# First attention: scores made once in rows, summed by the exponential, scaled on GpSimd and transposed by TensorE

## What was changed

- Scores are made once, in rows, with K1 and K2. VectorE takes minus the maximum; ScalarE takes four exponentials per head (one per query block) with that as bias, and each writes its row sums beside the result. VectorE inverts the sums, GpSimd multiplies the rows by them, TensorE transposes the ten causal 128x128 blocks, and VectorE (first four blocks) and ScalarE (the other six) copy them from PSUM.
- Gone are: the column scores, the turned maxima, Q2, the sums by a matrix of ones, GpSimd's additions and the logarithm. The factor 1/8 goes into the Q weights and bias.
- The heads of all batches are one sequence of 128, written out in full, with Q and K projected three heads ahead. The next batch's layer norm, transposes and values are made beside the heads of this one (buffers doubled), and the output projection, in two halves, beside head 1 of the next batch.

The diff, cut to its core (removed functions by their first lines):

```diff
-            def add_probs(i, h):
...
+            def scale_probs(n):
+                pool.wait_ge(inv_ready, n + 1)
+                for qt in range(TT):
+                    part = row_probs[:, n % 2, PROBS_AT[qt]:PROBS_AT[qt] + (qt + 1) * P]
+                    pool.tensor_scalar(part, part, sums_inv[:, n % 2, qt:qt + 1], None, ALU.mult).then_inc(scaled, 1)
...
+            root(0)
+            pool.wait_ge(wts_ld, 16 * 8)
+            add_bias(0)
+            for n, i, h in steps(-1):
+                if is_head(n + 1):
+                    scale_probs(n + 1)
+                if n >= 0 and i + 1 < B:
+                    if h == 2:
+                        root(i + 1)
+                    if h == 8:
+                        add_bias(i + 1)
...
+            def row_max(n):
+                if n >= 2:
+                    dve.wait_ge(exp_ready, TT * (n - 1))
+                for k, blocks in enumerate(ROW_SETS):
+                    dve.wait_ge(rows_psum, len(ROW_SETS) * n + k + 1)
+                    for qt in blocks:
+                        at = ROWS + ROWS_AT[qt]
+                        ins = dve.tensor_reduce(minus_max[:, n % 2, qt:qt + 1], ps[:, at:at + (qt + 1) * P], AX, ALU.max,
+                                                negate=True)
+                    ins.then_inc(max_ready, 1)
+            def take_turned(n):
+                dve.wait_ge(turned_0, n + 1)
+                if n >= SLOTS:
+                    dve.wait_ge(z_psum, (n - SLOTS) // 2 + 1)
+                dve.tensor_copy(probs[:, n % SLOTS, 0:S], ps[:, TURNED:TURNED + S]).then_inc(taken_0, 1)
+            def invert_sums(n):
+                dve.wait_ge(exp_ready, TT * (n + 1))
+                if n >= 2:
+                    dve.wait_ge(scaled, TT * (n - 1))
+                dve.reciprocal(sums_inv[:, n % 2, :], sums[:, n % 2, :]).then_inc(inv_ready, 1)
+            def q_part(m):
+                dve.wait_ge(q_hi, m + 1)
+                lo = Q1[DH0:P, m % SLOTS, :]
+                dve.scalar_tensor_tensor(out=lo, in0=ps[DH0:P, MISC:MISC + S], scalar=bq[DH0:P, m % H:m % H + 1],
                                          in1=lo.bitcast(F32), op0=ALU.add, op1=ALU.subtract).then_inc(q_lo, 1)
+            def k_part(m):
+                dve.wait_ge(k_hi, m + 1)
+                if m >= SLOTS:
+                    dve.wait_ge(rows_psum, len(ROW_SETS) * (m - SLOTS + 1))
+                dve.scalar_tensor_tensor(out=K2[0:DH0, m % SLOTS, :], in0=ps[0:DH0, MISC:MISC + S],
+                                         scalar=bk[0:DH0, m % H:m % H + 1], in1=K1[0:DH0, m % SLOTS, :].bitcast(F32),
                                          op0=ALU.add, op1=ALU.subtract).then_inc(k_lo, 1)
...
+            dve.wait_ge(tables_ready, 3)
+            for u in (1, 3, 5, 7):
+                take_v(0, u)
+            for n, i, h in steps(-LEAD):
+                if is_head(n + 1):
+                    row_max(n + 1)
+                if is_head(n):
+                    take_turned(n)
+                if is_head(n + 1):
+                    invert_sums(n + 1)
+                if h == 1 and n >= H:
+                    add_out(i - 1, 0)
+                if is_head(n + LEAD):
+                    q_part(n + LEAD)
+                    k_part(n + LEAD)
+                if h == 1 and n >= H:
+                    add_out(i - 1, 1)
+                if n >= 0 and i + 1 < B:
+                    if h < len(stages_of_batch):
+                        stages_of_batch[h](i + 1)
+                    if h in (9, 11, 13, 15):
+                        take_v(i + 1, h - 8)
...
+            def exponent(n):
+                if n >= 2:
+                    act.wait_ge(turned_123, n - 1)
+                for k, blocks in enumerate(ROW_SETS):
+                    act.wait_ge(max_ready, len(ROW_SETS) * n + k + 1)
+                    for qt in blocks:
+                        at, to, w = ROWS + ROWS_AT[qt], PROBS_AT[qt], (qt + 1) * P
+                        act.activation(row_probs[:, n % 2, to:to + w], ps[:, at:at + w], ACT.Exp,
+                                       bias=minus_max[:, n % 2, qt:qt + 1],
+                                       accum_out=sums[:, n % 2, qt:qt + 1]).then_inc(exp_ready, 1)
...
-                def max_part(h):
...
-                def recip_part(p):
...
+            def take_turned(n):
+                act.wait_ge(turned_123, n + 1)
+                if n >= SLOTS:
+                    act.wait_ge(z_psum, (n - SLOTS) // 2 + 1)
+                act.activation(probs[:, n % SLOTS, S:CAUSAL], ps[:, TURNED + S:TURNED + CAUSAL], ACT.Copy
+                               ).then_inc(taken_123, 1)
...
+            copy_x(0)
+            copy_ctx(0)
+            for u in (0, 2, 4, 6):
+                take_v(0, u)
+            for n, i, h in steps(-LEAD):
+                if is_head(n + 1):
+                    exponent(n + 1)
+                if is_head(n + LEAD):
+                    q_part(n + LEAD)
+                if is_head(n):
+                    take_turned(n)
+                if pair_of(n) is not None:
+                    take_z(pair_of(n))
+                if n >= 0 and i + 1 < B:
+                    if h == 5:
+                        copy_x(i + 1)
+                    if h == 7:
+                        copy_ctx(i + 1)
+                    if h in (9, 11, 13, 15):
+                        take_v(i + 1, h - 9)
+                if is_head(n + LEAD):
+                    k_part(n + LEAD)
...
-                def turn_max(h):
...
-                def score_cols(h):
...
-                def weigh_ones(p):
...
+            def score_rows(n):
+                pe.wait_ge(q_lo, n + 1)
+                pe.wait_ge(k_lo, n + 1)
+                s, read = n % SLOTS, 0
+                for blocks in ROW_SETS:
+                    read += len(blocks)
+                    if n:
+                        pe.wait_ge(exp_ready, TT * (n - 1) + read)
+                    for qt in blocks:
                         at, w = ROWS + ROWS_AT[qt], (qt + 1) * P
                         made = max(w, 2 * P)
+                        for keys, first in ((K1, True), (K2, False)):
+                            pe.matmul(ps[:, at:at + made], Q1[:, s, qt * P:(qt + 1) * P], keys[:, s, 0:made],
+                                      start=first, stop=False)
                         mm = pe.matmul(ps[:, at + w - P:at + w], identr[:, :], mask_qk[:, :], start=False, stop=True)
+                    mm.then_inc(rows_psum, 1)
+            def turn_probs(n):
+                pe.wait_ge(scaled, TT * (n + 1))
+                if n:
+                    pe.wait_ge(taken_0, n)
+                    pe.wait_ge(taken_123, n)
+                for kbs, signal in (((0,), turned_0), ((1, 3, 2), turned_123)):
+                    for kb in kbs:
+                        for qt in range(kb, TT):
+                            to, at = TURNED + COLS_AT[kb] + (qt - kb) * P, PROBS_AT[qt] + kb * P
+                            mm = pe.transpose(ps[:, to:to + P], row_probs[:, n % 2, at:at + P], ident[:, :])
+                    mm.then_inc(signal, 1)
...
+            def project_out(i, half):
+                pe.wait_ge(z_ready, NPAIR * (i + 1))
+                if half:
+                    pe.wait_ge(x_done, 2 * i + 1)
+                for p in range(NPAIR):
+                    for t in (0, 1):
+                        q0 = (2 * half + t) * P
+                        mm = pe.matmul(ps[:, OUT + t * D:OUT + (t + 1) * D], zT[:, p, q0:q0 + P], wo[:, p, :],
+                                       start=(p == 0 and t == 0), stop=(p == NPAIR - 1 and t == 1))
                 mm.then_inc(out_psum, 1)
+            turn_x(0)
+            turn_ctx(0)
+            pe.wait_ge(ctxT_ready, 1)
+            for u in range(8):
+                if u >= 2:
+                    pe.wait_ge(v_odd if u % 2 else v_even, u // 2)
+                project_v(0, u)
+            for n, i, h in steps(-LEAD):
+                if is_head(n + 1):
+                    score_rows(n + 1)
+                if is_head(n):
+                    turn_probs(n)
+                if h == 1 and n >= H:
+                    project_out(i - 1, 0)
+                if is_head(n + LEAD):
+                    project_q(n + LEAD)
+                if pair_of(n) is not None:
+                    weigh_v(pair_of(n))
+                ahead = n >= 0 and i + 1 < B
+                if ahead and h in (5, 7, 9, 11, 13, 15):
+                    pe.wait_ge(z_ready, (n - 1) // 2)
+                if ahead and h == 5:
+                    turn_x(i + 1)
+                if ahead and h == 7:
+                    turn_ctx(i + 1)
+                if ahead and h >= 9 and h % 2:
+                    pe.wait_ge(ctxT_ready, i + 2)
+                    project_v(i + 1, h - 9)
+                if is_head(n + LEAD):
+                    project_k(n + LEAD)
+                if ahead and h >= 9 and h % 2:
+                    pe.wait_ge(v_even, TT * (i + 1) + (h - 9) // 2 + 1)
```

(151 more changed lines are left out.)

409 lines of the change are left out of this document (64 added, 345 removed).

## The program it belongs to

```python
x = x + _L0_xattn_ref(_layernorm(x), ctx, ctx, W_Q, W_K, W_V, W_O, b_Q, b_K, b_V, b_O)   # the change acts here
x = x + _L0_ffn_ref(_layernorm(x), rhs)
x = x + _L1_xattn_ref(_layernorm(x), ctx, ctx, mask, w_q, w_k, w_v, w_o)
x = x + _L1_ffn_ref(_layernorm(x), ...)

def _L0_xattn_ref(query_input, key_input, value_input, W_Q, W_K, W_V, W_O, b_Q, b_K, b_V, b_O):
    q = jnp.einsum('bpm,hmd->bphd', fp8_round(query_input), fp8_round(W_Q)) + b_Q
    k = jnp.einsum('bpm,hmd->bphd', fp8_round(key_input), fp8_round(W_K)) + b_K
    v = jnp.einsum('bpm,hmd->bphd', fp8_round(value_input), fp8_round(W_V)) + b_V
    scores = jnp.einsum('bqhd,bkhd->bhqk', q, k) / 8.0
    scores = jnp.where(causal, scores, -1000.0)
    z = jnp.einsum('bkhd,bhqk->bqhd', v, softmax(scores))
    return jnp.einsum('bqhd,hdm->bqm', z, W_O) + b_O
```

## The kernel as it stood

| what | us |
|---|---|
| median time of 3 runs (2947.13 to 2953.08) | 2948.32 |
| the profiled execution, its time | 2949.12 |
| the profiled execution, span of its trace | 2947.5 |
| busy in the whole span: TensorE / VectorE / ScalarE / GpSimd | 2503.3 / 1853.9 / 1492.3 / 834.5 |
| window 430 to 530, in the first attention: TensorE / VectorE / ScalarE / GpSimd busy of 100 | 90.19 / 61.55 / 54.04 / 29.66 |
| granted clock of TensorE in that window, as a share of full speed | 0.98 |
| one head's column scores with masks, 472.30 to 474.14 | 1.84 |
| one head's row scores with masks, 474.14 to 475.28 | 1.14 |
| one pair's product of probabilities and values, from 425.19 | 2.38 |
| one projection of K (or Q), from 477.53 | 0.60 |
| the four matmuls that turn the maxima, from 476.84 | 0.40 |
| the sums by a matrix of ones, one pair, 475.82 to 476.91 | 1.09 |
| VectorE, once per batch: statistics, normalising, casts to fp8 (sum of their groups in 300 to 800, over 4) | 10.3 |

### Profiler output for the unedited kernel

One profiled execution on the slowest core, in us unless ns is written; L12 is line 12 of the kernel. 1 busy time (PEld: TensorE's weight loads), 2 busy tenths in 40 slices (PEclk: granted clock), 3 DMA queues, 4 the chain that ended last, 5 costly groups with the idle time before them and its releaser, 6 DMA issues. The chain is left out here.

```text
span 2947.5 us, 48555 instructions
## 1 busy us (share of the span) xinstructions
PE 2503.3 (85%) x16613; PEld 1614.4 (55%) x16613; DVE 1853.9 (63%) x3128; ACT 1492.3 (51%) x2079; POOL 834.5 (28%) x1005
## 2 busy tenths in 40 slices
PE   1899998999989967658999985769999759999998
PEld 0566665666656644423333332335555448888887
DVE  6656556565565538638888864657777446666664
ACT  2646455464554613225777761127666444444443
POOL 2323233232332311111111111111333423444543
PEclk9999999999999977777999996879999869999999
DMA  4000000000000038424333301232222153455542
GB/s 102 15 1 14 0 14 14 0 14 0 7 0 0 1 86 247 156 104 135 109 93 100 109 25 61 70 95 70 77 68 73 32 144 121 150 147 145 142 150 60
DMA packets 178473, 217.59 MB, mean 74 GB/s; under 512 B 45295, under 2 KB 123376, under 8 KB 178320
## 3 DMA queue, kind: packets, MB, share of 16 engines
q1 hardware_dynamic: 162560, 181.16, 20.6%
q0 software_dynamic: 15760, 34.40, 4.8%
HBM read 156.68 MB, written 64.55 MB: 75 GB/s over the span
## 5 line engine op out<-in xcount | busy, mean ns | idle before, releaser
L1088 DVE TENSOR_REDUCE l_maxes<-l_ps 128x2 fp32r<-128x1024 f32 x256 | 311.3, 1222 | 64.8 <-PE l_ps L966 61.5
L328 POOL TENSOR_TENSOR l_added_probs<-l_probs 128x384 f32<-128x384 f32 x128 | 133.3, 1042 | 622.2 <-ACT l_probs L567 622.2
L1141 ACT ACTIVATE l_probs<-l_ps 128x1024 f32<-128x1024 f32 x256 | 258.0, 1022 | 92.2 <-PE l_ps L1005 91.9
L460 DVE TENSOR_REDUCE l_maxes<-l_ps 128x1 fp32r<-128x128 f32 (+3 forms) x512 | 215.0, 482 | 80.2 <-PE l_ps L675 77.3
L1088 DVE TENSOR_REDUCE sa_maxes<-sa_ps 128x2 fp32r<-128x1024 f32 (+3 forms) x256 | 204.1, 821 | 80.4 <-PE sa_ps L974 80.3
L697 PE MATMUL l_ps<-l_Q,l_K 128*128 128x256 f32 (+2 forms) x512 | 204.7, 400 | 8.8 <-DVE l_V L468 6.3
L438 DVE SCALAR_TENSOR_TENSOR l_K<-l_ps,l_bk,l_K 64x512 fp32r<-64x512 f32 x128 | 95.1, 743 | 184.7 <-ACT l_K L541 184.7
L1141 ACT ACTIVATE sa_probs<-sa_ps 128x1024 f32<-128x1024 f32 (+1 forms) x192 | 165.8, 878 | 82.8 <-PE sa_ps L1014 82.8
L567 ACT ACTIVATE l_probs<-l_ps 128x1280 f32<-128x1280 f32 x128 | 157.6, 1231 | 72.7 <-PE l_ps L699 72.7
L560 ACT ACTIVATE l_Q<-l_ps 1x512 fp32r<-1x512 f32 x128 | 74.8, 584 | 204.1 <-PE l_ps L682 204.1
L698 PE MATMUL l_ps<-l_Q,l_K 128*128 128x256 f32 (+2 forms) x512 | 167.6, 327 | 0.0
(11 more groups left out here) (376 smaller groups left out, 6357.6 us busy)
## 6 DMA issues: line engine op xcount, KB each, us to landing
ex_raw<-in_L_ffn_w_dram SPq DMA_DIRECT2D x171, 256.0 KB, 3.6
l_QS<-l_q SPq DMA_DIRECT2D x192, 64.0 KB, 2.2
l_KS<-l_k SPq DMA_DIRECT2D x192, 64.0 KB, 2.2
sa_QS<-sa_q SPq DMA_DIRECT2D x192, 64.0 KB, 2.2
l_v<-kv_V SPq DMA_DIRECT2D x8, 1024.0 KB, 4.3
l_V<-l_v SPq DMA_DIRECT2D x32, 256.0 KB, 2.6
sa_KS<-sa_k SPq DMA_DIRECT2D x192, 32.0 KB, 1.9
X<-in_x_dram SPq DMA_DIRECT2D x8, 512.0 KB, 3.9
```

The costliest lines, as they stand in the source:

```text
L328: pool.tensor_tensor(added, probs[:, s, P:S], probs[:, s, COLS_AT[1]:COLS_AT[1] + S - P], ALU.add).then_inc(add_steps, 1)
L460: ins = dve.tensor_reduce(maxes[:, h % 2, qt:qt + 1], ps[:, at:at + (qt + 1) * P], AX, ALU.max)
L1088: dve.tensor_reduce(self.maxes[:, n % 3, slot:slot + HALF + 1:HALF], ps[:, to:to + 2 * BANK].rearrange("p (e m) -> p e m", e=2)[:, :, off: ...
L1141: act.activation(self.probs[:, n % 4, :, to:to + w], ps[:, at:at + 2 * BANK].rearrange("p (e m) -> p e m", e=2)[:, :, 0:w], ACT.Exp, scale ...
```

## Forecast, written ahead of the run

A loop through the engines' orders was taken as the bound: 6.4 us a head, 102 us for 16, plus unhidden work, 129 to 130 us a batch against 125, 36 us more over eight batches; 2980 us, range 2870 to 3050.

## Measured

The edit cost 1.7% of the run time.

The changed kernel took 3000.44 us (median of 4 runs, 2996.22 to 3002.28) against 2948.16 us before: a ratio of 1.0172, 95% interval 1.0154 to 1.019. It is slower by 52 us. The profiled execution's span is 2997.7 us against 2947.5.

The account below looks back on a forecast made before the run.

Parts of the forecast that it names:

- TensorE saves about 1 us a head: First attention: dropping row-score pass, turned maxima and half the sums, adding ten transposes, saves TensorE about 1 us a head.
- The forecast of 102 left: TensorE's work in a first-attention batch after the change: roughly 102 us, against 125 us a batch before.
- The round's 6.0 us: First attention, per head: maxima, last exponential, Q's split, K's projection and split, next maxima, plus hand-overs, sum to 6.0 us.
- the tail of the exponentials: Link of the per-head loop: ScalarE splits the next Q only behind the last exponential, about 0.6 us.
- The longer steps with a pair's product: First-attention steps where the pair's 2.4 us product delays K: about 6.75 us instead of 6.0.
- The sum per batch: First attention: 102 us for 16 heads plus work the loop does not hide, 129 to 130 us against 125.
- normalising, casts and values: Batch work the loop does not hide: VectorE's 10.3 us of normalising and casts, 4 us of values and copies.
- The output projection: Batch work the loop does not hide: some 13 of the output projection's 15 us.
- The size, 32 us forecast: Whole kernel: 2980 us predicted, from 36 us more over eight batches; chance of slower 0.60.

## Review

### Why the prediction was right, and where its terms were off

The forecast was 2980 us, slower, in a range of 2870 to 3050; the kernel took 3000.4 us against 2948.2 before.

**The main cause.** The change takes work off TensorE (busy 92% before, 79% after, of the same 500 us) and ties the engines into two loops, both longer than the 6.03 us that most steps (one head each) took before. The first runs over one head: the row maxima, the exponentials, the two splits of Q, the projection of K and its two splits, one behind the other, because each engine keeps its own order and the split of the next Q stands behind the exponentials. It takes 6.32 us. The second runs over two heads: the sums of a head, GpSimd's scaling of its rows, then in TensorE's order the transposes, the product of a pair with its values and K, whose splits lead to the sums of the head after the next. It takes 13.5 us a pair, as two steps of 6.32 and 7.22 or of 6.90 and 6.64, against 12.1 before. With only the order changed (Q's split moved ahead of the last two exponentials, K's projection ahead of the transposes) the kernel took 2949.0 us, 51 us less. Making one link of both loops twice, 0.74 us of VectorE work that splits K, cost 67 us; making an equal piece of VectorE work twice beside them cost 1 us.

**TensorE saves about 1 us a head, and that is lost: right in kind.** By its busy times TensorE saved 0.7 us a head: 114.4 us a batch before, 102.7 after. The forecast of 102 left came out, though its own figures, 90% of 125 us less 16, make 97. The ten transposes took 1.3 us, against an estimate of 1.1. The Trainium skill, Perfetto Trace Analysis, "Identifying the Most-Contended Engine", says to optimise the engine of the highest occupancy first, and to judge the room that TensorE has by its MFU (useful work as a share of the peak) or its weight loads and not by the busy share of its matmuls. The trace has the weight loads at 62% of these 500 us before and 58% after. What the runs add is that the busiest engine was relieved by 13 points and the kernel lost 52 us.

**The round's 6.0 us: right in kind, 0.3 short.** The term that was priced too low is the tail of the exponentials: 0.6 us was taken for the last one (its share by columns of the 1231 ns would be 0.49). In the changed kernel it was 1.05 us from the end of the maxima (526.99 us of the span) to the split of Q on ScalarE (528.04), since the four exponentials run behind the maxima, each with an accumulator read of 0.2 us that partly overlaps. The Trainium skill, Perfetto Trace Analysis, "Tensor Engine Instruction (MATMUL, LD_WEIGHTS)", calls VectorE, ScalarE and GpSimd strict queues; the 51 us that moving instructions in these queues gave back agree with it.

**The longer steps with a pair's product: 0.5 short, and the reason wrong.** Forecast were 6.75 us, by the product's 2.4 us delaying K; measured were 7.22. GpSimd was left out of the sum, without a reason. It scales one head in 4.27 us, TensorE's transposes wait for it, and the product stands behind the transposes. With the scaling cut to one column of each block these steps took 6.31 us where the granted clock was 1.00: there the product alone delays nothing. So of the 1.5 us that such a pair of heads lost against before, 0.9 came by way of GpSimd and the rest by the one-head round. In all, that run gained only 18.6 us (2981.9), with a granted clock of 0.93 instead of 0.96: four heads that took 25.25 us at a clock of 1.00 took 28.05 in another batch at 0.88. How much of the 52 us goes by GpSimd at an equal clock stays open.

**The sum per batch: 129 to 130 us forecast, 129.7 measured** (the mean of six inner batches, by the starts of the inversion; before 124.4 by the starts of the exponential). That it came out so closely is luck, since two errors cancel: 16 steps of 6.77 make 108 instead of 102, and normalising, casts and values came to 8 instead of 14, the remainder of the sum. The output projection came as forecast: the step that holds it took 19.87 us, 13.1 above the average one, against 13. Carrying heads across the batch edge did save what it was to save: the edge cost 26 us more than a step before (32.0 to 6.0), and 13.1 now. The steps (16 times 0.74, 11.8 us) and the exposed VectorE work took all of it back.

**The size, 32 us forecast and 52 measured.** The sum of the forecast was 36 us for eight equal batches. From the first to the last of the marks above it was 55.7 us more: the first batch 3.1 less, six inner batches 31.8 more, the last 27.0 more; the stages behind gave some of it back. The step that was mis-sized is the last batch. Before, its 15 intervals were free of the edge (88.6 us); now they hold the output projection of the batch before and the longer steps (115.6 us).

**Left open.** TensorE's granted clock was 0.96 in these 500 us against 0.99 before; how much of the 52 us that is was not isolated. Two measurements speak against its being the main part: four heads of the changed kernel took 27.07 us at a clock of 1.00 and, in another batch, 28.00 at 0.91, and with only the order changed the kernel took the time of before at a clock of 0.97.

### What to carry to other kernels

When several engines in fixed order serve a software pipeline, add up the links from one head's first instruction to the same instruction of the next head, and of the head after the next, across the engines' orders, also through an engine that seems to have room (here GpSimd, busy 58%). If such a loop is longer than the busiest engine's work, relieving that engine gains nothing. Work that only feeds a later head (here the split of Q and K, three heads ahead) can go in front of the long links of this head; here that, with the transposes moved behind K's projection, gave 51 us. To find out whether an instruction lies in the round, make it twice: here 67 us against 1 us for equal work on the same engine.

### What the hardware showed beyond expectation

GpSimd's multiplication by a value per partition is slower per column than its addition of two tiles: 606 ns for 128 columns and 1.57 us for 512 in most heads (a few longer calls lift the mean to 1742 ns), or 2.5 ns for each further column, against 2.1 for the addition before the change (459 ns for 128, 997 for 384 at the median). The Trainium skill, GPSIMD Engine Reference, "Engine selection", calls one-input work on GpSimd roughly line-rate and two-input work about twice as slow as VectorE. By that the multiplication should be the cheaper of the two per column; here it is the dearer one, and the measurement decides.

With less for GpSimd to do, TensorE's granted clock was lower: 0.93 in 300 to 800 us with the scaling cut to one column, 0.96 in the changed kernel. In that run the clock was 1.00 from 526.0 to 532.3 us, in which TensorE was busy for 5.87 of 6.30 us; in the next 7.7 us, of which it was busy for 5.64, the mean was 0.90, so that it stood at its lower level of 1.2 GHz instead of 2.4 for part of them. The same four heads took 25.25 us in a batch where the clock was 1.00 and 28.05 in one where it was 0.88. A wait taken away on one engine was partly paid back in the speed of another; what the run would have won at the upper level throughout was not tried.
